# Per-interval orders of the blocks of three engines in a fused decoder layer

**Profile.** One profiled execution on the slowest core, in us unless ns is written; L12 is line 12 of the kernel. 1 busy time (PEld: TensorE's weight loads), 2 busy tenths in 40 slices (PEclk: granted clock), 3 DMA queues, 4 the chain that ended last, 5 costly groups with the idle time before them and its releaser, 6 DMA issues.

```text
span 1582.6 us, 19664 instructions
## 1 busy us (share of the span) xinstructions
PE 1351.5 (85%) x5696; PEld 876.9 (55%) x5696; DVE 1330.4 (84%) x2308; ACT 932.9 (59%) x2074; POOL 866.0 (55%) x621
## 2 busy tenths in 40 slices
PE   4148989999898988989898998989899898999996
PEld 3025656555565656556565655646565564656664
DVE  4988898988889898888989888898988889787443
ACT  4446656656566665665666566566656656654443
POOL 3777665655566465556646655664655666463000
PEclk9558999999999999999999999999999999999998
DMA  7031202030210203021120302111030201200000
GB/s 232 4 114 35 80 12 100 4 111 8 81 37 22 93 4 111 7 81 37 36 79 4 111 7 81 37 39 76 4 111 7 81 34 41 75 4 1 4 1 7
DMA packets 33931, 79.75 MB, mean 50 GB/s; under 512 B 4864, under 2 KB 16448, under 8 KB 33824
## 3 DMA queue, kind: packets, MB, share of 16 engines
q1 hardware_dynamic: 33376, 78.29, 14.7%
q10 hardware_dynamic: 448, 0.20, 0.1%
HBM read 75.86 MB, written 2.62 MB: 50 GB/s over the span
## 4 chain that ended last, share of the span: by engine, by line
PE 40%; DVE 32%; issue 15%; ACT 5%; POOL 1%; DVEq 0%; ACTq 0%; POOLq 0%
PE gb L426 13%; DVE hst L971 11%; PE sm L438 5%; DVE ysum L982 5%; DVE mx L997 4%; PE st L416 3%; PE st L417 3%; PE st L418 3%; PE mf L455 3%; DVE acc L1132 2%; DVE vz L1035 2%; PE qz L582 2%; ACT da L662 2%; DVE acc L1023 1%; ACT x L674 1%
## 5 line engine op out<-in xcount | busy, mean ns | idle before, releaser
L870 POOL TENSOR_TENSOR hc<-hst,c_all 128x512 f32<-128x512 f32 x248 | 324.8, 1310 | 453.1 <-DVE hst L971 453.1
L426 PE MATMUL gb<-p_t,ctx 128*97 128x512 f32 x1024 | 538.2, 607 | 0.1
L971 DVE TENSOR_TENSOR_SCAN hst<-da,db 128x512 f32<-128x512 f32 x256 | 392.3, 1533 | 26.0 <-issue 21.7
L863 POOL TENSOR_TENSOR db<-dtu,b_all 128x512 f32<-128x512 f32 x256 | 391.6, 1533 | 1.3
L997 DVE TENSOR_REDUCE mx<-sm 128x1 fp32r<-128x1024 f32 x256 | 311.3, 1216 | 77.3 <-PE sm L438 77.3
L654 ACT ACTIVATE p_t<-st 128x512 f32<-128x512 f32 x512 | 302.0, 590 | 71.2 <-PE st L418 67.6
L416 PE MATMUL st<-q_hi,key_hi 97*128 97x512 f32 x512 | 321.4, 628 | 0.6 <-issue 0.6
L662 ACT ACTIVATE da<-dt,a_neg 128x255 f32<-128x255 f32 x512 | 229.0, 498 | 23.0 <-POOL dt L905 22.7
L438 PE MATMUL sm<-key_hi,q_hi 96*128 96x512 f32 x512 | 180.1, 434 | 51.2 <-DVE mx L997 45.2
L417 PE MATMUL st<-q_lo,key_hi 97*128 97x512 f32 x512 | 204.6, 400 | 0.0
L418 PE MATMUL st<-q_hi,key_lo 97*128 97x512 f32 x512 | 202.8, 396 | 0.0
(11 more groups left out here) (156 smaller groups left out, 1932.0 us busy)
## 6 DMA issues: line engine op xcount, KB each, us to landing
b_all<-bc_rows SPq DMA_DIRECT2D x64, 512.0 KB, 6.4
c_all<-bc_rows SPq DMA_DIRECT2D x64, 512.0 KB, 7.4
x_t<-in_x_t SPq DMA_DIRECT2D x16, 128.0 KB, 2.0
x_tok<-in_x SPq DMA_DIRECT2D x16, 128.0 KB, 2.1
out<-out_tok SPq DMA_DIRECT2D x16, 128.0 KB, 4.7
w<-in_w SPq DMA_DIRECT2D x2, 512.0 KB, 6.6
p_t<-in_wq_t SPq DMA_DIRECT2D x1, 512.0 KB, 6.3
p_t<-in_wo SPq DMA_DIRECT2D x1, 512.0 KB, 7.7
```

The costliest lines, as they stand in the source:

```text
L426: m = mm(gb[0:CD + 1, :], ctx_1[:, kt, :], p_t[:, kt, :, :].rearrange("p a q -> p (a q)"), start=kt == 0, stop=kt == KT - 1)
L863: tt(db[:, n % RING], dtu[:, :, :], b_all[:, n:n + 1, :].to_broadcast([128, CT, L]), ALU.mult).then_inc(db_ready, 1)
L870: tt(hc[:, n % RING], hst[:, n % RING], c_all[:, n:n + 1, :].to_broadcast([128, CT, L]), ALU.mult).then_inc(hc_ready, 1)
L971: v.tensor_tensor_scan(rows, decays, drives, 0.0, ALU.mult, ALU.add).then_inc(scan_done, 1)
```

**Old kernel.**

| what | value |
|---|---|
| time, median of 3 runs | 1585.43 us (1584.96 to 1586.05) |
| the profiled execution | 1584.36 us, span 1582.6 us |
| TensorE matmul busy | 1351.5 us (85%) |
| VectorE busy | 1330.4 us (84%) |
| ScalarE busy | 932.9 us (59%) |
| GpSimd busy | 866.0 us (55%) |

**Task.**

```python
x = _layernorm(x + _L0_attn_ref(x, ...))             # mixer: projection, convolution, scan over 16 states, gate
x = _layernorm(x + _L0_xattn_ref(x, ctx_768, ...))   # 8 heads, softmax over 1024 keys
x = _layernorm(x + _L0_ffn_ref(x, ...))              # 8 experts, top 2
...
dA = jnp.exp(dt[..., None] * A)                      # "decay", 16 states
dBu = (dt * u)[..., None] * Bm[:, :, None, :]        # "drive"
h = dA_t * h + dBu_t                                 # "scan" over time, for each state
y = jnp.einsum('lbin,bln->bli', h_seq, Cm)           # read out, and summed over the states
```

**Change tried.** The blocks of the TensorE, ScalarE and VectorE programs become small functions with unchanged bodies, and for each of the eight intervals their order is written out. In `SCANS`, state 12 moves from the third place of interval 3 to the first of interval 4; in `DECAYS`, state 6 moves from interval 1 to interval 0, state 7 to the first place of interval 1, and state 14 to the second place of interval 4. GpSimd's program is unchanged, but it reads `SCANS`. The core of the diff:

```diff
-SCANS = [(4, None, None), (5, 6, None), (7, 8, 9), (10, 11, 12), (None, None, 13), (14, 15, None), (None, None, 0), (1, 2, 3)]
-
-DECAYS = [(5, None, None), (6, 7, None), (8, 9, 10), (11, 12, 13), (14, None, None), (15, None, None), (None, 0, 1), (2, 3, 4)]
+SCANS = [(4, None, None), (5, 6, None), (7, 8, 9), (10, 11, None), (12, None, 13), (14, 15, None), (None, None, 0), (1, 2, 3)]
+
+DECAYS = [(5, None, 6), (7, None, None), (8, 9, 10), (11, 12, 13), (None, 14, None), (15, None, None), (None, 0, 1), (2, 3, 4)]
...
+                    elif h == 3:
+                        query()
+                        scores_0()
+                        weigh_before_2()
+                        scores_1()
+                        mean_squares()
+                        row_scores_0()
+                        weigh_before_3()
+                        scores_2()
+                        row_scores_1()
+                        transpose_x2()
+                        weigh_0()
+                        output_of_head()
+                        router_logits()
+                        scores_3()
+                        transpose_max()
+                        weigh_1()
+                    elif h == 4:
+                        scores_0()
+                        weigh_before_2()
+                        query()
+                        step_projection()
+                        scores_1()
+                        row_scores_0()
+                        first_layer_early()
+                        weigh_before_3()
+                        scores_2()
+                        row_scores_1()
+                        weigh_0()
+                        output_of_head()
+                        scores_3()
+                        second_layer()
+                        experts_of_last()
+                        transpose_max()
+                        weigh_1()
...
+                    elif h == 7:
+                        scores_0()
+                        weigh_before_2()
+                        transpose_x1()
+                        scores_1()
+                        query_of_next()
+                        weigh_before_3()
+                        row_scores_of_next_0()
+                        weigh_0()
+                        output_of_head()
+                        row_scores_of_next_1()
+                        scores_2()
+                        input_projection()
+                        scores_3()
+                        transpose_max()
+                        weigh_1()
...
+                    if h == 0:
+                        row_max_0()
+                        low_query()
+                        scan_a()
+                        row_max_1()
+                        add_heads()
+                        scan_b()
+                        convolve_01()
+                        convolve_23()
+                        scan_c()
...
+                    elif h == 3:
+                        low_query()
+                        centre_1()
+                        row_max_0()
+                        scan_a()
+                        row_max_1()
+                        normalised_channels()
+                        add_heads()
+                        scan_b()
+                        scan_c()
+                    elif h == 4:
+                        probabilities()
+                        low_query()
+                        row_max_0()
+                        scan_a()
+                        row_max_1()
+                        add_heads()
+                        scan_b()
+                        rank_and_weights()
+                        add_experts()
+                        experts_of_last()
+                        scan_c()
...
+                    elif h == 7:
+                        gate_log()
+                        low_x1()
+                        scan_a_of_next()
+                        low_query()
+                        row_max_0()
+                        row_max_1()
+                        scan_b()
+                        add_heads()
+                        scan_c()
```

More of the change, by code:

```diff
@@ L509, in iteration @@
                     pairs = HEADS // 2 * i + (h - LAG) // 2
[L510 to L564, removed]
@@ L586, in iteration @@
[L586 to L619, removed]
@@ L620, in iteration, with scores_0, transpose_x1 @@
-                    if valid_head(g):
-                        weigh(g, hd, 1, pairs)
+                    def scores_0():
+                        if valid_head(g):
+                            scores(g, hd, 0)
+                    def transpose_x1():
+                        if valid(js) and h == 7:
+                            pe.wait_ge(normed[0], QT * (js + 1))
+                            bank_free("x1", js)
+                            for qt in range(QT):
+                                m = nc.tensor.transpose(mf[:, 128 * qt:128 * qt + 128], x1[:, qt, :], ident[:, :])
+                            m.then_inc(mf_full, 1)
@@ new lines, in weigh_before_2, with query, mean_squares @@
+                    def weigh_before_2():
+                        if valid_head(g - 1):
+                            weigh(g - 1, (hd - 1) % HEADS, 2, pairs)
+                    def query():
+                        if valid_head(g + 2) and h < HEADS - 1:
+                            queries(i, g, h, nh)
+                    def mean_squares():
+                        if valid(jf) and h == 3:
+                            pe.wait_ge(xd_sq_ready, jf + 1)
+                            bank_free("mean", jf)
+                            mm(mf[0:G3, 0:L], group_mean[:, :], xd_sq[:, :], start=True, stop=True).then_inc(mf_full, 1)
@@ new lines, in step_projection, with first_layer @@
+                    def step_projection():
+                        if valid(jf) and h == 4:
+                            pe.wait_ge(xn_ready, jf + 1)
+                            bank_free("dt", jf)
+                            for ct in range(CT):
+                                m = mm(mf[:, L * ct:L * ct + L], dt_w[:, 128 * ct:128 * ct + 128], xn[0:R, :], start=True, stop=True)
+                            m.then_inc(mf_full, 1)
+                    def first_layer():
+                        if experts and h in (5, 6, 1):
+                            shared_hidden(je, HIDDEN_AT[h])
@@ new lines, in scores_1, with query_of_next, row_scores_0, weigh_before_3 @@
+                    def scores_1():
+                        if valid_head(g):
+                            scores(g, hd, 1)
+                    def query_of_next():
+                        if valid_head(g + 2) and h == HEADS - 1:
+                            queries(i, g, h, nh)
+                    def row_scores_0():
+                        if valid_head(g + 2) and h < HEADS - 1:
+                            row_scores(g + 2, nh, 0)
+                    def weigh_before_3():
+                        if valid_head(g - 1):
+                            weigh(g - 1, (hd - 1) % HEADS, 3, pairs)
@@ new lines, in scores_2, with row_scores_of_next_0, row_scores_1, transpose_x2 @@
+                    def scores_2():
+                        if valid_head(g):
+                            scores(g, hd, 2)
+                    def row_scores_of_next_0():
+                        if valid_head(g + 2) and h == HEADS - 1:
+                            row_scores(g + 2, nh, 0)
+                    def row_scores_1():
+                        if valid_head(g + 2) and h < HEADS - 1:
+                            row_scores(g + 2, nh, 1)
+                    def transpose_x2():
+                        if valid(jx) and h == 3:
+                            pe.wait_ge(normed[1], QT * (jx + 1))
+                            bank_free("x2", jx)
+                            for qt in range(QT):
+                                m = nc.tensor.transpose(mf[:, 128 * qt:128 * qt + 128], x2[:, qt, :], ident[:, :])
+                            m.then_inc(mf_full, 1)
@@ new lines, in first_layer_early, with gate_projection @@
+                    def first_layer_early():
+                        if experts and h == 4:
+                            shared_hidden(je, HIDDEN_AT[h])
+                    def gate_projection():
+                        if valid(jf) and h == 0:
+                            bank_free("gate", jf)
+                            for ct in range(CT):
+                                m = mm(mf[:, L * ct:L * ct + L], in_w[:, I + 128 * ct:I + 128 * ct + 128], x_t[:, :], start=True, stop=True)
+                            m.then_inc(mf_full, 1)
@@ new lines, in weigh_0, with out_projection @@
+                    def weigh_0():
+                        if valid_head(g):
+                            weigh(g, hd, 0, pairs)
+                    def out_projection():
+                        if valid(js) and h == 6:
+                            pe.wait_ge(y_ready, js + 1)
+                            bank_free("out", js)
+                            for qt in range(QT):
```

(227 more changed lines are left out.)

649 lines of the change are left out of this document (381 added, 268 removed).

**Outcome.** Run time went down by 9.7%.

The changed kernel takes 1432.45 us in the median (1431.04 to 1433.71), against 1585.74 us in the runs beside it: a ratio of 0.903 (95% interval 0.901 to 0.905), 153 us less. The prediction was 1552 us.

A forecast was written before the change was run, and what follows sets the result against it. The prediction bounded the gain by some of the roughly 10 us each engine idles per period. Gains of 1.9, 1.0 and 0.7 us less 1.2 gave net 2.4, 33 us over about 14 periods: 1552 us, range 1515 to 1592 us.

The forecast's parts named there:

- TensorE's wait for the head sum: Query bank: head sums ahead of the second scan free it earlier; 1.0 us per period counted of 4.7 us in two.
- The change adds and removes no work, so at most some of the roughly 10 us that each idles per period can come back.: Steady period of 92.16 us: TensorE and VectorE wait for each other; only part of each one's roughly 10 us idle returns.
- The scan moved out of interval 3 into VectorE's idle time in interval 4: Scan and state sum go between interval 4's two maxima, so its maxima start earlier: 1.9 us gained per period.
- The gate's logarithm ahead of the low part of x1: On VectorE, it fills part of the 3.5 us wait in two periods there: 0.7 us gained, an estimate.
- The new wait of VectorE for TensorE's head output ahead of the head sum: Head sum directly after the second maximum in most intervals may wait for TensorE's output: 1.2 us per period given back.
- the strongest way to a slower time: Head sum's new wait in six intervals, 5.2 us per period against 3.6 gained: about 1608 us; slower by over 0.2%: 0.21.

**Why the prediction was wrong in size.**

The direction was right: faster, for reasons of waits between TensorE and VectorE. The size was not: 33 us were predicted and 153 us came, outside the range.

**The main cause** is that VectorE's order and TensorE's order were changed together, around one bank of PSUM: TensorE's waits went, and with them the falls of its granted clock. The head sum (VectorE's adding of a head's output) frees the bank into which TensorE writes the next query. With VectorE's order alone put back the changed kernel took 1560.90 us (128 us of the 153 lost), and with nothing but the head sum put back in four intervals 1524.60 us (92 us lost), TensorE waiting 59.3 us over the span for the bank. In the kernel before, the moved head sum alone gave 1579.88 us (6 to 7 us less), TensorE's new order alone 1599.80 us (13 us more), and both together 1536.81 us (50 us less). Neither gains much alone, though each cuts TensorE's idle time (9.7 us a period before the change) by 1.8 and 0.8 us: the waits that are left stand so that the granted clock is 0.95 instead of 0.98, and TensorE's busy time grows by 1.7 and 2.0 us. Together the idle time falls by 3.1 us and the busy time stays as it was. In the changed kernel TensorE has 1.7 us of idle time a period at a clock of 1.00. These two lists are half of the gain: the whole new orders of VectorE and TensorE, without ScalarE's and the moved scan and decays, took 1509.38 us, 77 us less than before the change. The other half needs ScalarE's order and the places, which cost 41 and 27 us when undone singly.

Point by point:

- TensorE's wait for the head sum, of which 1.0 us per period was counted. This is the term that was mis-sized most: with the head sum put back the periods were 86.0 to 89.1 us against 81.2 us, 4.8 to 8.0 us. The row of before showed a wait of 2.3 us a period, but that is what was left with a list which asked late; what the block is worth shows only with the list that asks early. Of the 6.9 us in the mean, 4.5 are idle time of TensorE and 2.5 its busy time, at a clock of 0.97 instead of 1.00; the sum had no term for the clock.
- "The change adds and removes no work, so at most some of the roughly 10 us that each idles per period can come back." This step failed too. Equal work isn't equal busy time: in a period VectorE's busy time fell from 81.8 to 74.9 us and TensorE's from 82.3 to 79.5 us, a term that the sum put at nothing. The period could shrink by 11.0 us, more than TensorE's whole idle time of before. But the bound is not what kept the number low: 8.2 of the 11.0 us are TensorE's idle time, where the whole sum came to 2.4.
- ScalarE's order, which the sum put at nothing: undone alone it cost 41 us. In the old order a decay pair of 0.90 us and the inverse root stood ahead of the normalisation that TensorE's transposition waits for; that this block carries most of the 41 us is not shown.
- TensorE's own order beyond the query, not counted either: all of TensorE's order undone, the query with it, cost 47 us.
- The scan moved out of interval 3 into VectorE's idle time in interval 4, taken as 1.9 us per period: with the old places of scans and decays the period was 1.6 us longer and the time 27 us. This term was about right.
- The gate's logarithm ahead of the low part of x1, taken as 0.7 us per period: VectorE's wait there fell from 1.7 to 0.2 us a period. What this move is worth was not measured by itself.
- The new wait of VectorE for TensorE's head output ahead of the head sum, taken as 1.2 us per period to be given back, and the strongest way to a slower time: in the changed kernel it did not come. VectorE waits 0.2 us a period there. It did come with the head sum moved alone in the kernel before, where these waits rose from 41.3 to 76.1 us over the span. The block moved in four intervals and not in the six that the prediction counted: in intervals 4 and 6 no scan stands in the second place, so there was nothing to move it ahead of.

The costs of undoing VectorE's order, TensorE's, ScalarE's and the places are 128, 47, 41 and 27 us, 243 us in all for a gain of 153. They can't be shares of it: each was measured with the other three in place, and a wait that is put back in one list delays what the others stand for.

A rival was that the gain comes of VectorE meeting GpSimd less. VectorE's scans took 1.533 us in the mean before the change and 1.313 us after. But with the head sum put back a period's scans were as short as in the changed kernel (20.5 and 20.2 us, 24.5 before the change) and 92 us were lost. The shorter scans do not carry that part. VectorE's other operations took longer there (its busy time was 77.7 us a period against 74.9), and some of these, as the first half of the convolution in interval 0, stand ahead of the head sum. How much of the gain the shorter VectorE operations are worth was not measured by itself.

**What to carry to other kernels.**

When two engines are each busy some 90% of a period and wait for each other, judge an order by both lists at once: moving a block in one list alone can gain nothing or lose, as 7 us less and 13 us more here became 50 us less together. Read TensorE's granted clock beside its idle time: here each move alone cut the idle time and lost it again as busy time at a lower clock. A wait in the trace prices a move only for the lists as they stand. Busy time isn't a floor: look at how far the same operation's durations differ within the period, since what stretches it (here a product on GpSimd at the same time, or a lower clock after a wait) can go away when the order changes.

**What the runs showed of the hardware.**

A scan on VectorE and a product on GpSimd do not run side by side: one of the two, in most cases the one that starts later, takes its time after the other. The timeline of the kernel before, both engines, in interval 3:

```profile
780.09 1.28 POOL L870 TENSOR_TENSOR hc<-hst,c_all 128x512 f32<-128x512 f32 x1
780.22 2.23 DVE L971 TENSOR_TENSOR_SCAN hst<-da,db 128x512 f32<-128x512 f32 x1 [1.57 <-issue]
781.33 2.20 POOL L863 TENSOR_TENSOR db<-dtu,b_all 128x512 f32<-128x512 f32 x1
```

The product that starts first takes its usual 1.28 us; the scan, 0.13 us behind it, takes 2.23 us where it takes 1.21 alone, and the next product, which starts before the scan ends, 2.20 us. The recorded start does not always tell which one waits: in the changed kernel a product recorded 0.07 us ahead of a scan took 2.33 us, and the scan 1.21. The row maximum, which reads PSUM, stays at 1.21 us beside a product. The Trainium skill, "SBUF — State Buffer", section "Who interferes with whom", says that a VectorE instruction with two inputs in SBUF contends with a GpSimd instruction that reads SBUF. These rows agree, 2.23 us against 1.21.

A wait of TensorE can cost more than its length. In the kernel with the head sum put back, TensorE idled 1.81 us, and the window that follows shows the clock:

```profile
748.90:752.50 3.60, 3.60 (x10) 2.09 (x9) 3.21 (x8) 2.06 (x6) 2.07 (x2) 0.60 0.00 0
```

The granted clock is 0.60 there, most of the stretch at 1.2 GHz and the rest at 2.4; a pair of weighing matmuls took 1.88 us in it, against 1.02 us at a clock of 1.00. The wait of 2.11 us that came 22 us earlier in the same trace was followed by no such fall: the weighing pairs after it took 1.02 us. In the changed kernel's steady periods the clock is 1.00 throughout.
